# Linear attention on token partitions, the row maxima merged per half and the context rounded by GpSimd, in one fused cross-attention, feed-forward and expert kernel

## The chip, the cores and the metric

One core of one Trainium2 chip runs the kernel. The metric is device time in microseconds (us), the median over executions. The time of the kernel before is the median of three.

## The reference

`x` is 1024 tokens of 128 features, `ctx` 6404 context rows of 128 features; all is float32. Four residual steps follow each other:

```python
x = x + softmax(layernorm(x) @ ctx.T) @ ctx                    # step 0: 1024 x 6404 scores
x = x + ffn(layernorm(x))                                      # step 1: 512 of 1536 hidden units, up to 3 rounds
# ffn: h = relu(x @ Wm.T) on the active units; x = h @ Wp.T; logits of 1536 units from the mean token;
#      the top 512 become the next active set; stop when fewer than 70% of them are new
q, k, v = (layernorm(t @ w) for t, w in ((layernorm(x), wq), (ctx, wk), (ctx, wv)))   # 16 heads of 8
q, k = relu(q) + 1e-6, (relu(k) + 1e-6) * mask
kv = einsum('nd,ne->de', k, v)                                 # per head, summed over the context
att = (q @ kv) / (q @ k.sum(context) + 1e-6)                   # step 2: linear attention, per head
x = x + layernorm(att.reshape(-1, 128) @ dense_w + dense_b)    # heads are laid out before tokens here
g = sigmoid(x_n @ gate_w.T); top 4 of 16 experts, weights normalised                 # step 3
x = x + sum_e w_e * (silu(x_n @ win_e) * (x_n @ vin_e)) @ wout_e + shared expert
```

The `reshape` of step 2 does not undo the head split: a row of 128 values holds one head of 16 tokens, so the values of a token move across partitions before `dense_w`.

## The kernel before

Features lie on the 128 partitions and tokens on the free axis, in two halves of 512 (`j` = 0, 1). The five engines have programs of their own, written in order by hand; semaphores tie them together. Nothing is scheduled by a tool, so an instruction that waits holds back all that stands behind it on its engine.

**Start.** TensorE centres x, ScalarE squares it and takes Ln and Exp for the root (`ln_root`, L575 and L576) and its square (`ln_root_square`, L581), VectorE finishes the layer norm (L854, L860, L865) into `y`. ScalarE rounds `y` to `y_hi` (L668) and the first context group to `c_hi` (L611); matmuls in fp32r (a rounded float32) take hi and lo parts.

**Pass 1** (`body`, `rough`) walks through 10 context groups of 640 rows; for each, 8 tiles of 128 tokens get rough scores on TensorE (L1237) and a maximum over the group on VectorE (`maxima`, L898, 80 in all). Between them TensorE centres the next context group (`differ`) and projects k and v (`project`, L1226), and ScalarE copies these and sums their squares (L638).

**Transition.** VectorE merges the maxima (`row_max`, L904); TensorE clears the accumulators (L1283) and transposes the maxima to a row (L1290, 8 transposes); ScalarE negates that into `y_hi`'s first row (`shift`, L684), where it is added to every score. Before it, ScalarE takes the roots for the norms of k and v (L558 to L560), and VectorE refines them (L908 to L912).

**Pass 2** goes over 51 context tiles: scores (L1302 to L1304), Exp on ScalarE (L691, L692), `e_lo` and `e_sum` on VectorE (L919, L922), weighted sums (L1309 to L1311). Per group ScalarE rounds the context to `cn_hi` (L698), and GpSimd makes `cn_lo` (L504) and scales k and v (L491 to L498).

**Tail.** VectorE divides by `e_sum` (`w`, L941 to L944), adding to `x`; TensorE accumulates k'v over 51 tiles in pieces (`add_kv`, L1340, two instructions of 128x130 a tile) between the steps that the layer norms need: layer norm 1, the 512-unit feed-forward (`raise_tile`, `lower_tile`), `x_ahead` = x + the feed-forward (L953), its centring, layer norms 2 and 3 (of the query). `sum_heads` (L1021 to L1029) makes the per-head k'v and k sums, `queries` the q's (L1036, L1037), `attend` multiplies them (`kv_b`, `k_den`), `attended` divides (L1044 to L1049), `turn` (L1414) and `group` (L1420) move heads before tokens with transposes and copies by ScalarE (L745, L750), then `dense` follows. Interleaved are the logits (`second_layer`, L968) and the ranks: VectorE makes 12 masks `in_front` (L985, L986), TensorE sums them (L1480), and a count decides whether a further round runs (`go_on`, L1084; here it does not). Then come layer norms 4 and 5, the gate, the combine weights `comb`, and 18 expert products (`in_products`, `sum_up`).

## Time and profile before

| | |
|---|---|
| median of three executions | 360.0 us (358.88, 360.0, 360.24) |
| profiled execution, its own time | 360.56 us |
| its span, first to last instruction | 358.7 us |
| start, 0 to 14 | 14 us |
| pass 1, 14 to 77.6 | 63.6 us |
| transition, 77.6 to 84.7 | 7.1 us |
| pass 2, 84.7 to 222.5 | 137.8 us |
| tail, 222.5 to 358.7 | 136.2 us |
| busy: PE, VectorE, ScalarE, GpSimd | 340.8, 271.3, 238.0, 121.1 us |
| mean granted TensorE clock | 0.979 of full |

The span leaves out 1.9 us of the execution's own time. Times of rows count from the span's start. An engine's busy share is a mean over stages: what a stage is worth is read from the instruction that waited in it.

### The profile page before, as it was taken

Reading aid. Unit: us, or ns where it says so; the run is one execution under the profiler, and the core shown is the slowest. Engines: PE = TensorE matmul, PEld = TensorE weight load, DVE = VectorE, ACT = ScalarE, POOL = GpSimd, SP = SyncE. Lnnn points to the kernel's source line nnn. Section 1 sums busy time; section 2 is a strip of 40 time slices with the busy share of each in tenths; the row PEclk is TensorE's granted clock in tenths of the full one; section 3 lists DMA queues with packets and bytes.
Section 4 is the critical chain, followed back from the end, with each engine's and each line's share of the span. In section 5 each row is a group of like instructions: output and inputs, shape, how many; then the busy total and the mean of one; then the engine's idle time right before and its main releaser. Section 6 shows DMA issues by size and latency. Waiting matters only on the chain.

```text
span 358.7 us, 5330 instructions
## 1 busy us (share of the span) xinstructions
PE 340.8 (95%) x1461; PEld 246.3 (69%) x1461; DVE 271.3 (76%) x456; ACT 238.0 (66%) x575; POOL 121.1 (34%) x112
## 2 busy tenths in 40 slices
PE   8999999999999999999999999999997998999994
PEld 5778778756888888888888887644732763767661
DVE  3999999987888988888888899950374886864232
ACT  3998898988878778877878776464346526733220
POOL 5523122217437347296665290000000000006850
PEclk9999999999999999999999999999976989999999
DMA  4121121750303305305113000000000002009901
GB/s 135 37 76 37 37 73 37 251 188 35 110 0 110 110 0 175 104 5 175 70 40 110 9 6 3 0 0 1 2 0 0 2 0 66 1 24 232 221 2 64
DMA packets 10603, 22.83 MB, mean 64 GB/s; under 512 B 2084, under 2 KB 3240, under 8 KB 10584
## 3 DMA queue, kind: packets, MB, share of 16 engines
q1 hardware_dynamic: 10144, 22.44, 20.9%
q10 hardware_dynamic: 440, 0.16, 0.2%
q8 instruction: 8, 0.13, 0.2%
q14 instruction: 11, 0.09, 0.1%
HBM read 15.32 MB, written 0.59 MB: 44 GB/s over the span
## 4 chain that ended last, share of the span: by engine, by line
PE 80%; ACT 10%; DVE 6%; issue 2%; POOL 1%; ACTq 0%; DVEq 0%; POOLq 0%
PE ps L1185 11%; PE ps L1309 7%; PE ps L1310 7%; PE ps L1304 7%; PE ps L1302 6%; PE ps L1303 6%; PE ps L1311 6%; PE ps L1523 4%; PE ps L1237 4%; PE ps L1226 4%; ACT junk L638 4%; PE ps L1340 3%; PE ps L1366 2%; PE ps L1504 2%; PE ps L1502 2%
## 5 line engine op out<-in xcount | busy, mean ns | idle before, releaser
L919 DVE TENSOR_TENSOR e_lo<-ps,e_hi 128x512 fp32r<-128x512 f32 (+1 forms) x102 | 70.0, 686 | 17.2 <-ACT ps L692 17.1
L691 ACT ACTIVATE e_hi<-ps 128x512 fp32r<-128x512 f32 (+1 forms) x102 | 60.6, 595 | 28.8 <-PE ps L1304 28.2
L922 DVE TENSOR_TENSOR e_sum<-ps,e_sum 128x512 f32<-128x512 f32 (+1 forms) x102 | 69.4, 681 | 0.0
L898 DVE TENSOR_REDUCE pmax<-ps 128x1 f32<-128x640 f32 (+1 forms) x80 | 61.9, 822 | 2.0 <-PE ps L1237 1.6
L692 ACT ACTIVATE ps<-ps 128x512 f32<-128x512 f32 (+1 forms) x102 | 60.7, 595 | 0.0
L533 POOL TENSOR_TENSOR e<-z 128x512 f32<-128x512 f32 x15 | 19.0, 1290 | 114.8 <-DMA z<-share_rows 110.7
L1237 PE MATMUL ps<-c_hi,y_hi 128*128 (+2 forms) x160 | 48.9, 387 | 3.8 <-ACT c_hi L611 2.3
L1304 PE MATMUL ps<-y_hi,w_lo 128*128 128x512 f32 x102 | 40.7, 399 | 0.0
L1302 PE MATMUL ps<-y_hi,w_hi 128*128 128x512 f32 x102 | 40.4, 396 | 0.0
L1303 PE MATMUL ps<-y_lo,w_hi 128*128 128x512 f32 x102 | 40.2, 394 | 0.0
L1309 PE MATMUL ps<-e_hi,cn_hi 128*128 128x512 f32 x100 | 39.7, 397 | 0.3 <-DVE e_lo L919 0.2
L1310 PE MATMUL ps<-e_lo,cn_hi 128*128 128x512 f32 x100 | 39.7, 397 | 0.0
L1311 PE MATMUL ps<-e_hi,cn_lo 128*128 128x512 f32 x100 | 38.8, 388 | 0.0
L1237 PEld LDWEIGHTS ps<-c_hi,y_hi 128*128 128x128 f32 x160 | 27.4, 188 | 15.4 <-DVE pmax L898 5.8
L504 POOL TENSOR_TENSOR cn_lo<-c_in,cn_hi 128x640 fp32r<-128x640 f32 x10 | 15.8, 1576 | 62.3 <-ACT cn_hi L698 62.3
L638 ACT ACTIVATE junk<-z 128x128 f32 (+1 forms) x102 | 30.2, 300 | 2.0
L1226 PE MATMUL ps<-w_kv,c_in 128*128 128x256 f32 x102 | 30.8, 383 | 0.0
L473 POOL TENSOR_TENSOR c_lo<-e,c_hi 128x640 f32 (+1 forms) x11 | 16.0, 1458 | 40.5 <-ACT e L616 40.5
L1130 DVE TENSOR_TENSOR z<-ps,c_in 128x512 f32<-128x512 f32 x16 | 11.0, 691 | 21.5 <-PE ps L1504 17.3
L799 ACT ACTIVATE c_in<-ps 128x512 f32<-128x512 f32 x18 | 10.6, 596 | 21.8 <-PE ps L1504 21.8
L1302 PEld LDWEIGHTS ps<-y_hi,w_hi 128*128 128x128 f32 x102 | 19.1, 188 | 5.1 <-issue 0.5
L1309 PEld LDWEIGHTS ps<-e_hi,cn_hi 128*128 128x128 f32 x100 | 18.7, 187 | 5.7 <-DVE e_lo L919 1.2
(231 smaller groups left out, 632.2 us busy)
## 6 DMA issues: line engine op xcount, KB each, us to landing
z<-share_rows SPq DMA_DIRECT2D x16, 256.0 KB, 7.7
c_in<-in_ctxT SPq DMA_DIRECT2D x10, 320.0 KB, 2.9
w_hi<-c_hi SPq DMA_DIRECT2D x10, 320.0 KB, 2.5
w_lo<-c_lo SPq DMA_DIRECT2D x10, 320.0 KB, 3.0
c_in<-in_ctx SPq DMA_DIRECT2D x10, 320.0 KB, 3.4
wm<-in_wmT SPq DMA_DIRECT2D x1, 768.0 KB, 5.0
wp<-in_wpT SPq DMA_DIRECT2D x1, 768.0 KB, 6.1
e<-in_e_win SPq DMA_DIRECT2D x1, 576.0 KB, 3.8
```

Source lines behind the costliest of these rows:

```text
L691: a.activation(e_hi[rows, buf, half(j)], bank, ACT.Exp)
L692: a.activation(bank, bank, ACT.Exp).then_inc(e_ready, 1)
L898: v.tensor_reduce(pmax[:, group, m:m + 1], ps[:, bank:bank + 2, 0:width], AX_XY, ALU.max)\
L919: v.tensor_tensor(e_lo[rows, buf, half(j)], bank, e_hi[rows, buf, half(j)].bitcast(F32), ALU.subtract).then_inc(p_ready, 1)
L922: v.tensor_tensor(e_sum[rows, half(j)], bank, e_sum[rows, half(j)], ALU.add)\
L1237: ins = mm(ps[:, bank + b, 0:width], w, c_hi[:, bass.ds(col, width)], start=True, stop=True)
L1302: mm(out, hi, y_hi[:, half(j)], start=True, stop=False)
L1303: mm(out, hi, y_lo[:, half(j)], start=False, stop=False)
L1304: mm(out, lo, y_hi[:, half(j)], start=False, stop=True).then_inc(s_ready, 1)
L1309: mm(out, hi, e_hi[rows, buf, half(j)], start=False, stop=False)
L1310: mm(out, hi, e_lo[rows, buf, half(j)], start=False, stop=False)
L1311: mm(out, lo, e_hi[rows, buf, half(j)], start=False, stop=stop).then_inc(p_free, 1)
```

## The change

1. Start: on ScalarE `c_hi` goes between the two halves' roots and `y_hi` of half 0 ahead of the second square. `w_dense` is loaded with its rows in another order, by four DMAs behind the table load; its mean (`dense_mean`) is taken by itself.
2. End of pass 1: `row_max` is merged per half; the clearing of the accumulators uses fp32r and sits in pass 1's last steps; the transposes of the maxima use a rounded identity (`ident_r`), in fp32r; GpSimd rounds the context (`cn_hi`) itself (`split_keys`); the roots of the k and v norms come after 4 tiles (`STARTED`) of pass 2.
3. Tail: `x_base` holds the attention's contribution; TensorE accumulates centre(x) and centre(x_base) (`centre_first`, `centre_on`) in place of an addition ahead of it, and GpSimd adds it to x (`x_moved`) and takes half of the relu of k (`kv_relu_rest`). `KV_CUTS` cuts the k'v pieces anew. `sum_heads` stands behind layer norm 2 and the first queries.
4. Attention: `den` and `num` are products with q as the stationary operand (one head row of 64 tokens at a time), so results lie on 64 token partitions; `turn` goes away, `group` has 16 transposes in place of 32, the division is on 64 partitions, 256 and 512 columns.
5. Ranks: GpSimd makes 4 of the 12 masks and the tie mask; the ranks come behind `dense`; layer norm 4 of half 0 stands ahead of the verdict. Layer norm 5 centres `x_base` early and adds `center_g` (centre times gamma) times y. The 14 `keep_busy` matmuls ahead of it are gone. `y_lo` goes to GpSimd, the gate is cut in halves, the last output in quarters.

```diff
-KV_CUTS = (0, 15, 18, 21, 24, 30, 36, 44, TILES)
-KV_FIRST = KV_CUTS[4]
+KV_CUTS = (0, 8, 14, 16, 24, 32, 38, TILES)
+KV_FIRST = 24
...
+            def split_keys(i, u):
+                pool.wait_ge(cn_in[u], i * 16 + 16)
+                pool.wait_ge(p_free, i * 2 * BODY + 2 * GT * u + 4)
+                pool.sem_inc(waited, 1)
+                g.tensor_copy(cn_hi[:, u, :], cn[:, u, :]).then_inc(cn_high[u], 1)
+                pool.wait_ge(cn_high[u], i + 1)
...
+            for j in range(NH):
+                tokens = range(j * LT // NH, (j + 1) * LT // NH)
+                maxima(LC, GROUPS - 1, tokens)
...
+                v.tensor_reduce(row_max[:, tokens[0]:tokens[-1] + 1],
+                                pmax[:, :, tokens[0]:tokens[-1] + 1].rearrange("p g m -> p m g"), AX_X, ALU.max).then_inc(pmax_set, 1)
...
+            def centre_on(k, j, weights, source, way=first):
+                mm(ps[:, LN_BANKS[k][j][0], :], weights[:], source[:, half(j)], start=False, stop=True).then_inc(way["ln"][0], 1)
+            def centre_first(k, j):
+                mm(ps[:, LN_BANKS[k][j][0], :], center[:], x[:, half(j)], start=True, stop=False).then_inc(x_read, 1)
...
+            def attend(way):
+                keep_busy(DEN_BANK, 3)
+                pe.wait_ge(way["q_set"], NH)
+                pe.wait_ge(kv_heads, 2)
+                by_row = q[:].rearrange("p (b n) -> p n b", n=HEADS)
                 for n in range(HEADS):
+                    ins = mm(ps[0:NB, DEN_BANK, n * HEADS:(n + 1) * HEADS], by_row[:, n, :], k_den[:], start=True, stop=True)
+                ins.then_inc(way["den_set"], 1)
+                keep_busy(0, 2)
+                rows = HEADS // len(NUM_BANKS)
+                for c, bank in enumerate(NUM_BANKS):
+                    by_depth = ps[0:NB, bank, :].rearrange("p (d n h) -> p n d h", n=rows, h=HEADS)
+                    for n in range(rows):
+                        ins = mm(by_depth[:, n], by_row[:, c * rows + n, :], kv_b[:].rearrange("p (d h) -> p d h", h=HEADS),
+                                 start=True, stop=True)
+                    ins.then_inc(way["num_set"], 1)
+                    if c % 2 == 1:
+                        keep_busy(0, c + 1)
...
+            group(first)
+            dense(first)
+            variance(4, 0)
+            for f in range(POOL_FIRST):
                 pe.wait_ge(front_set, f + 1)
...
-            dense(first)
-            keep_busy(2, 14)
```

On ScalarE at the start, ahead of pass 1, before (L575, L576, L581 are Ln, Exp and square; `z` is scratch):

```order
L575 ACTIVATE z<-ps,eps 128x512
L576 ACTIVATE z<-z 128x512
L581 ACTIVATE z<-z 128x512
L611 ACTIVATE c_hi<-ps,ident 128x640
L668 ACTIVATE y_hi<-y 128x512
```

and at the same place now, where the second half's three are L641, L642 and L647:

```order
L672 ACTIVATE c_hi<-ps,ident 128x640
L641 ACTIVATE z<-ps,eps 128x512
L642 ACTIVATE z<-z 128x512
L729 ACTIVATE y_hi<-y 128x512
L647 ACTIVATE z<-z 128x512
```

The second half's Ln, Exp and square moved behind `c_hi`, and the square behind `y_hi` of half 0.

On VectorE between the feed-forward and the queries, before (L958, L959 pool the tokens, L1021 to L1029 are `sum_heads`, L963 is r1, L854 to L865 layer norm 2 of half 1):

```order
L958 TENSOR_TENSOR pooled<-pool_sum 128x1
L959 TENSOR_SCALAR pooled<-pooled 128x1
L1021 COPY kv_s<-ps 128x2
L1022 TENSOR_TENSOR junk<-ps,gamma_r 128x128
L1023 SCALAR_TENSOR_TENSOR junk<-beta_r,kv_s,junk 128x128
L1027 TENSOR_TENSOR kv_b<-junk,head_mask 128x16x8
L1029 TENSOR_SCALAR k_den<-head_mask,kv_s 128x16x8
L1066 COPY dense_bc<-ps 128x1
L963 TENSOR_SCALAR r_b<-ps 32x128
L854 SCALAR_TENSOR_TENSOR y<-ps,z 128x512
```

and now (L1079 is the first of `sum_heads`, L908 the first of layer norm 3, L1094 makes the queries):

```order
L1025 TENSOR_SCALAR pooled<-pooled 128x1
L1118 COPY dense_bc<-ps 128x1
L1029 TENSOR_SCALAR r_b<-ps 32x128
L912 SCALAR_TENSOR_TENSOR y<-ps,e 128x512
L918 SCALAR_TENSOR_TENSOR e<-ps,eps,e 128x512
L923 SCALAR_TENSOR_TENSOR y<-e,y 128x512
L908 SCALAR_TENSOR_TENSOR y<-ps,gamma_nh,z 128x512
L918 SCALAR_TENSOR_TENSOR z<-ps,eps,z 128x512
L923 SCALAR_TENSOR_TENSOR y<-z,y 128x512
L1094 TENSOR_SCALAR z<-y,beta_eps 128x512
L1079 COPY kv_s<-ps 128x2
```

`sum_heads`, which waits for the last k'v piece, moved from ahead of r1 and layer norm 2 to behind the first queries.

On TensorE from the last feed-forward product to the first query product, before (L1366 the last lowering product, L1340 `add_kv`, the rows of L1185 by their operands):

```order
L1366 MATMUL ps<-z,wp 128x512 x2
L1340 MATMUL ps<-z 128x130 x20
L1185 MATMUL ps<-z,center 128x512
L1185 MATMUL ps<-y,w_q 128x512
```

and now:

```order
L1440 MATMUL ps<-z,wp 128x512 x2
L1400 MATMUL ps<-z 128x130 x8
L1406 MATMUL ps<-e_sum,center 128x512
L1244 MATMUL ps<-y,w_q 128x512
```

Twelve of the 20 k'v tiles left this place for later ones, and the centring now takes the feed-forward's own sum (`e_sum` holds it) onto an accumulator that has x in it.

On TensorE the attention, before (`turn` is L1414, `group` L1420, the ranks L1477 and L1480):

```order
L1185 MATMUL ps<-c_in,kv_b 128x512
L1414 MATMUL ps<-ident,y 32x128 x16
L1396 MATMUL ps<-ident,e 128x1 x12
L1185 MATMUL ps<-cn_hi,ones_r 128x512 x3
L1414 MATMUL ps<-ident,y 32x128 x16
L1420 MATMUL ps<-ident,z 128x32 x32
L1477 MATMUL ps<-cn_lo,ones_r 128x512
L1480 MATMUL ps<-e_hi,ones_r 128x512 x4
```

and now (`cn_hi,ones_r` are the `keep_busy` products):

```order
L1244 MATMUL ps<-cn_hi,ones_r 128x512 x3
L1481 MATMUL ps<-k_den,z 64x16 x16
L1244 MATMUL ps<-cn_hi,ones_r 128x512 x2
L1488 MATMUL ps<-kv_b,z 64x8x16 x8
L1244 MATMUL ps<-cn_hi,ones_r 128x512 x2
L1488 MATMUL ps<-kv_b,z 64x8x16 x8
L1244 MATMUL ps<-cn_hi,ones_r 128x512 x4
L1498 MATMUL ps<-ident,z 128x64 x16
L1244 MATMUL ps<-z,w_dense 128x512 x2
L1244 MATMUL ps<-z,mean_w 128x512
L1556 MATMUL ps<-e_hi,ones_r 128x512 x4
```

The 32 `turn` transposes and half of `group`'s are gone, and `dense` moved ahead of the ranks.

## Rows read from the trace of the kernel before

**Rows 1.** Windows by stage: busy us (instructions) of each engine, granted clock, DMA, GB/s.

```profile
84.70:222.50 137.80, 137.80 (x592) 110.87 (x592) 123.12 (x199) 109.03 (x207) 74.98 (x56) 1.00 0.20 67
262.00:294.00 32.00, 28.53 (x115) 15.97 (x114) 24.86 (x52) 13.20 (x21) 0.00 (x0) 0.79 0.00 1
```

**Rows 2.** Timeline of ScalarE, start: begin, duration, line, operation [idle before].

```profile
10.53 0.63 ACT L576 ACTIVATE z<-z 128x512 f32<-128x512 f32 x1
11.73 0.78 ACT L611 ACTIVATE c_hi<-ps,ident 128x640 fp32r<-128x640 f32 x1
```

**Rows 3.** Timeline of VectorE, start.

```profile
9.29 0.75 DVE L854 SCALAR_TENSOR_TENSOR y<-ps,y_scale,z 128x512 f32<-128x512 f32 x1 [1.07 <-ACT z L576]
...
13.04 0.69 DVE L865 SCALAR_TENSOR_TENSOR y<-z,y 128x512 f32<-128x512 f32 x1
14.07 1.56 DVE L898 TENSOR_REDUCE pmax<-ps 128x1 f32<-128x640 f32 x2 [0.35 <-PE ps L1237]
```

**Rows 4.** Timeline of TensorE, end of pass 1.

```profile
76.59 1.88 PE L1283 MATMUL ps<-e_sum,center 128*128 128x512 f32 x4
78.40 1.91 PE L1290 MATMUL ps<-ident,row_max 128*1 128x128 f32 x16
...
83.50 0.51 PE L1309 MATMUL ps<-e_hi,cn_hi 128*128 128x512 f32 x1
```

**Rows 5.** Timelines of ScalarE, VectorE and GpSimd, same stretch.

```profile
80.90 0.74 ACT L698 ACTIVATE cn_hi<-c_in 128x640 fp32r<-128x640 f32 x1
...
77.66 0.29 DVE L904 TENSOR_REDUCE row_max<-pmax 128x8 f32<-128x80 f32 x1
82.75 0.69 DVE L919 TENSOR_TENSOR e_lo<-ps,e_hi 128x512 fp32r<-128x512 f32 x1 [2.49 <-ACT ps L692]
...
81.72 1.57 POOL L504 TENSOR_TENSOR cn_lo<-c_in,cn_hi 128x640 fp32r<-128x640 f32 x1 [8.79 <-ACT cn_hi L698]
```

**Rows 6.** Timeline of TensorE, tail, feed-forward to queries.

```profile
252.39 4.63 PE L1340 MATMUL ps<-z 128*128 128x130 f32 x40
256.86 1.02 PE L1185 MATMUL ps<-z,center 128*128 128x512 f32 x2
263.37 3.78 PE L1185 MATMUL ps<-wc,r_b 32*128 32x512 f32 x6 [0.88 <-DVE r_b L963]
267.07 2.08 PE L1185 MATMUL ps<-y,w_q 128*128 128x512 f32 x2
```

**Rows 7.** Timeline of VectorE, tail, same stretch.

```profile
261.66 0.16 DVE L1021 COPY kv_s<-ps 128x2 f32<-128x2 f32 x1 [6.32 <-PE ps L1340]
264.73 0.69 DVE L865 SCALAR_TENSOR_TENSOR y<-z,y 128x512 f32<-128x512 f32 x1
276.17 0.43 DVE L1037 TENSOR_SCALAR c_in<-c_in 128x512 f32<-128x512 f32 x1
```

**Rows 8.** Two windows inside the tail (columns as in rows 1).

```profile
266.00:275.00 9.00, 8.31 (x10) 2.35 (x8) 4.02 (x8) 3.56 (x6) 0.00 (x0) 0.50 0.00 0
289.00:293.00 4.00, 4.00 (x11) 2.89 (x11) 3.62 (x10) 0.00 (x0) 0.00 (x0) 0.57 0.00 0
```

**Rows 9.** Timelines of TensorE and VectorE, attention to layer norm 5.

```profile
284.51 3.71 PE L1420 MATMUL ps<-ident,z 32*128 32x32 f32 x32
293.05 1.88 PE L1185 MATMUL ps<-z,w_dense 128*128 128x512 f32 x4
...
293.25 0.69 DVE L1084 TENSOR_SCALAR_CACHE_REDUCE e<-ps 128x512 f32<-128x512 f32 x1 [0.64 <-PE ps L1480]
306.72 0.69 DVE L865 SCALAR_TENSOR_TENSOR y<-e,y 128x512 f32<-128x512 f32 x1
```

**Rows 10.** Timelines of TensorE and VectorE, experts; GpSimd's lines by form.

```profile
316.23 1.04 PE L1538 MATMUL ps<-ident,comb 128*16 128x128 f32 x8 [0.80 <-DVE comb L1121]
...
353.42 0.69 DVE L1138 TENSOR_TENSOR x<-ps,x 128x512 f32<-128x512 f32 x1 [0.17 <-PE ps L1523]
...
L478 POOL TENSOR_TENSOR y_lo<-y,y_hi 128x512 fp32r<-128x512 f32 x2 | 3.0, 1520 | 6.3 <-ACT y_hi L668 6.3
```

More of the change, by code:

```diff
@@ L58 @@
 EPAIRS = NE * EH // P
[L59 removed]
+NB = L // HEADS
 UNITS = EPAIRS + 1
@@ L403, in pass2_loads @@
                         load_expert_part(parts[u])
-            with sp.Fori(0, EW_AFTER) as i:
+            for i in range(EW_AFTER):
                 pass2_loads(i)
+            sp.wait_ge(diff_lo, GROUPS + 1 + SLOTS)
             assert EW_AFTER * SLOTS * GC >= N_EW
@@ L514, in split_expert_part @@
                 g.tensor_tensor(c_lo[:, cols], e_raw, c_hi[:, cols].bitcast(F32), ALU.subtract).then_inc(expert_split, 1)
-            with pool.Fori(0, EW_AFTER) as i:
+            for u in range(SLOTS):
+                pass2_group(0, u, False)
+            with pool.Fori(1, EW_AFTER) as i:
                 for u in range(SLOTS):
@@ L599, in _ @@
                                                          engine=mybir.EngineType.Activation, ins=[], outs=[]))
+            rows = HEADS // len(NUM_BANKS)
+            for c in range(len(NUM_BANKS)):
+                part = slice(c * rows * DEPTH, (c + 1) * rows * DEPTH)
+                act.dma_start(w_dense[part, :], t["dense_w"][part, :].rearrange("(n d) m -> d n m", n=rows)).then_inc(dense_in, 16)
             act.sem_inc(e_ready, E_CREDIT)
@@ L809, in _ @@
             further_step(1)
-            copy_logits(1)
+            for b in range(FULL // HALF):
+                copy_logits(1, b)
             act.wait_ge(verdict, 2)
@@ L818, in _ @@
                     ln_root_square(k, j, again)
-            for j in range(NH):
-                att_inverse(j, again, link_on)
-            regroup(again, link_on)
+            attention(again, link_on)
             act.br("act_onward")
@@ L1149, in _ @@
             spread_r1(1)
-            logits_max(1, link_on)
+            for b in range(FULL // HALF):
+                bank_maximum(1, b, link_on)
+            logits_max(link_on)
             own_logits(1, link_on)
@@ L1255, in body @@
                         step = ("ppppddpp", "ppppdd--")[u][m]
-                        if step == "d" and not (last and u == 1):
+                        if step == "d" and last and u == 1:
+                            pe.wait_ge(diff_copied, GROUPS + 2)
+                            pe.wait_ge(zeroed, 1)
+                            mm(ps[:, m, :], ones_r[:], e_lo[:, 1, half(m - 4)], start=True, stop=False)
+                        elif step == "d":
                             differ(1 - u, part, i * 16 + 32, i * SLOTS + u + 3)
@@ L1426, in dense @@
                 for j in range(NH):
+                    pe.wait_ge(way["att_in"], j + 1)
                     one(ps[:, LN_BANKS[4][j][0], :], w_dense[:], att[:, half(j)], way["ln"][0])
-                for j in range(NH):
-                    variance(4, j, way)
+            pe.wait_ge(centred, 4)
             pe.wait_ge(ln_out, NH + 1)
```

556 lines of the change are left out of this document (305 added, 251 removed).

## The prediction, made before the changed kernel ran

> **What bounds the kernel now.** I read the windows by stage first, since the engine shares of the whole span mix stages with different limits, then the timelines of each engine around the edits. Pass 2 is TensorE's: it is busy for all of 137.80 us at a granted clock of 1.00, 592 instructions, so 0.233 us for each fp32r product of 512 columns [rows 1]. ScalarE, VectorE and GpSimd have slack there (109, 123 and 75 us busy), so work that the change takes from ScalarE in pass 2 (the rounding of the context, 0.74 us a group, ten groups) is worth nothing by itself. Pass 1 is a loop of VectorE's maxima, TensorE and ScalarE. Its 80 maxima stand in one row behind the last layer norm of the start: the first maximum starts 0.35 us after that norm frees VectorE [rows 3], so a later norm moves all of pass 1. The rest, 14 us of start, 7 of transition and 136 of tail, is chains, where the wait that ends last sets the time. The reader is to look at the brackets: VectorE waits 2.49 us for the first Exp of pass 2 [rows 5], and 6.32 us for the last k'v piece, with the r1 layer and layer norm 2 queued behind that wait [rows 7].
>
> **Start: +0.7.** On ScalarE a pass of 512 columns takes 0.63 and `c_hi` 0.78 [rows 2]. `c_hi` now stands ahead of the second half's Ln and Exp, and its inputs are there when the first square ends, so these two end some 0.75 later. The second square, moved behind `y_hi` of half 0 too, ends about 13.25 where it ended 11.82. VectorE's second layer norm then ends 14.5 to 14.9 in place of 13.73 (13.04 + 0.69) [rows 3]. The first maximum came at 14.07, so 0.4 to 0.8 of the delay passes through. Against it stands that `y_hi` of half 0 comes 0.4 earlier, which only lets TensorE wait for a free bank. `w_dense`, behind the table load, costs three small VectorE instructions ahead of the first layer norm; that one waited 1.07 us anyway [rows 3], which hides some 0.8 of them. If the load lands later than 8, each us late is a us of pass 1. I take +0.7, with 0.3 and 1.5 as ends.
>
> **Transition: -1.7.** Before, the last maximum ended at 77.62 and the weighted sums started at 83.50 [rows 4]: 5.9 us. In it TensorE's clearing (1.88) ran past the end of the maxima, 16 passes of transposes took 1.91 [rows 4], ScalarE had the norms' roots ahead of the shift and 0.74 of `cn_hi` between the shift and the first Exp, and VectorE waited for that Exp until 82.75 [rows 5]. Now the clearing is in idle places of pass 1 and half of the maxima are merged and transposed before the last one comes. The merge costs one more reduction (0.29, half of it new) in VectorE's row [rows 5]. The rest of the chain is one merge of four columns, four transposes (0.12 each by 1.91/16, in place of 16 passes), a shift and a score. The first score can start near 78.7 in place of 80.24, the first `e_lo` near 80.7 in place of 82.75. The bounds: -2.0 is the whole VectorE wait of 2.49 less 0.3 of the extra merge and 0.2 of bank waits; -1.0 keeps only `cn_hi` and a third of the transposes. I take -1.7.
>
> **Inside pass 2: +0.2.** The roots and five small VectorE instructions now stand behind tile 4. They take about 1.3 us of VectorE, where there are (137.8 - 123.1)/50 = 0.3 us of slack a tile [rows 1]. TensorE runs ahead on its scores, so 0 to 0.5 show. GpSimd's rounding is a new instruction ahead of `cn_lo`, 0.6 to 0.8 for 640 columns against 1.57 for `cn_lo` [rows 5]; GpSimd is busy 75 of 138 us, so 10 x 0.7 fit. The first two groups are split before pass 2's scales are due, when GpSimd was idle 8.79 us.
>
> **Tail to the queries: -6.0.** (a) One VectorE pass fewer (0.69) ahead of layer norm 1: -0.65. (b) Between the last feed-forward product and centring 2 stood 40 instructions of `add_kv`, 4.63 us [rows 6], 0.116 each; 16 stay, 1.85. The feed-forward's sum is ready before they end, so -2.7 more, -3.3 in all. (c) VectorE waited for the k'v sum until 261.66, so r1 came at 263.04, TensorE's second layer waited 0.88 for it, and layer norm 2 of half 1 ended at 265.42 [rows 6, 7]. Without `sum_heads` in the way it ends near 260.5: -4.9 in all. (d) From there to the last query 11.2 us passed (to 276.60) [rows 7], 9 of them at a granted clock of 0.50 [rows 8], where a product pair took 2.08 instead of 1.02 [rows 6]. The fall came right after TensorE's waits at 262 to 263. Now 27 k'v tiles (6.3 us) fill this place, and 13 of them and the second layer lie ahead of layer norm 3 of half 1: some 10.1 us at the full clock, -6.0 in all.
>
> **Attention: -5.7 more, then given back in part.** Before, 16.45 us went from the last query to `dense` at 293.05 [rows 9], with two turns, copies on 32 partitions and all ranks ahead of it. Now: three `keep_busy` (0.7); `den`, 32 passes of 16 columns, which no row of before has at this place, between 1.9 and 3.7 (0.116 each, as the transposes of `group`, 3.71/32 [rows 9]), I take 2.8; `num`, 32 passes at 0.116, 3.7; four `keep_busy` between, 0.9; the last division, 0.7; half of 16 transposes, 0.9; a copy, 0.6. That is 10.3, and 10.7 with hand-overs: `dense` near 281.3, -11.7 against before. But the ranks now come behind it. Thirteen products (3.0) start when VectorE has its eight masks, near 284, so the ranks end near 287.3, the verdict (before: 293.25 + 0.9 [rows 9]) near 288.8. TensorE then branches (0.9), centres `x_base` twice (1.9) and adds `center_g` y (0.9); square, variance, Ln, Exp, square and three VectorE passes follow. `y` of layer norm 5, half 0, ends near 298.1 in place of 307.41 [rows 9]: **-9.3**. So of 11.7 some 2.4 go to the verdict that now ends last. `y_lo` on GpSimd takes 1.52 [rows 10] where VectorE took half, hidden by `comb`, for which TensorE waits anyhow (0.80 [rows 10]). The experts keep their pace. The last addition is 256 columns instead of 512: -0.3 to -0.6 of 0.69 [rows 10] and of its transfer, I take -0.5.
>
> **TensorE's clock: +1.0.** Before, the clock fell to 0.57 of full, a mean over 289 to 293 [rows 8], right behind the transposes of `group` [rows 9]; that cost 4 x 0.43 = 1.7 us of TensorE time. The changed kernel has the same kind of work, small products and transposes, ahead of `dense`. I put 1.0 for it, with 0 and 4 as ends, 4 being such a fall from `dense` through the ranks and layer norm 5 (about 9 us of products, less the waits that hide half).
>
> A rule speaks here: the Trainium skill, "TensorE: Matmul & The Clock Gate" (Part 4: PE-mode transpose), says that transposes don't count as busy work for the clock in the way of products, so that the full clock does not engage. The fall at 289 behind 32 transposes agrees, with its 0.57. By the rule alone the fall would reach through `dense` and the ranks, and the sum would be 351.0 - 1.0 + 4.0 = 354.0.
>
> **Sum.** +0.7 - 1.7 + 0.2 - 9.3 - 0.5 + 1.0 = -9.6, against the profiled execution's own 360.56: **351.0 us**. That execution is 0.56 above the median of 360.0, against which it is -2.5%. About 0.5% (1.8 us) is what a measurement of this kernel can tell from no change.
>
> **Rivals.**
> - *The clock stays low.* From the small products on, TensorE runs at half rate through `dense`, ranks, layer norm 5 and the gate. For it: two falls in this very stretch before, and 14 `keep_busy` products that are gone. Against it: 11 new ones inside the attention. Price: 4 to 5 us over a full clock, 354 to 355. The rule above is of this case.
> - *The chains close up.* The verdict is no hindrance, `den` takes 1.9 and the full 2.0 of the transition comes: 351.0 - 1.0 (clock) - 0.9 - 0.3 - 2 of the 2.4 = 346.8. For it: the masks' last VectorE work may end earlier with GpSimd taking five of the thirteen. Against it: VectorE has 4 us of masks behind the divisions.
> - *GpSimd becomes the link.* It must move x, make `x_base`, four masks and `y_lo`; what took VectorE 0.69 takes it 1.5 [rows 10]. Each of three places on TensorE's path that waits for it costs about 0.8: 353.4.
> - *Slower than before.* The context split on GpSimd ends late for every group of pass 2 and TensorE waits in each. It decides from 1.2 us a group on (9.6 over 8 groups). Then 361 or more. For it: GpSimd's split and the scaling of k and v share one row. Against it: rounding and `cn_lo` take 2.3 us of 13.8 a group, and GpSimd waited 8.79 us for `cn_hi` at first and was busy 54% of pass 2 [rows 1, 5].
> - *The verdict takes it back.* The ranks, now behind `dense`, wait for GpSimd's five masks; if these end at 293 in place of 284, the verdict comes when it came before, and layer norm 5 too: 351.0 + 9 = 360. Against it: the masks need VectorE's logits only, and five masks at 1.5 are 7.5 us from about 273 on.
>
> **How the numbers follow.** The forecast (349 to 352.5) 0.50, the clock 0.18, closing up 0.12, GpSimd as the link 0.10, the verdict 0.05, slower 0.05. The range reaches to 346.5 and 355.5: it leaves out the last two cases (0.10) and about 0.08 at the edges of the clock's and of closing up. Faster by over 0.5% are the first four cases, 0.90; within 0.5% the verdict's, 0.05; slower the last, 0.05.
>
> **What would show it.** The first maximum at 14.5 to 14.9; the first `e_lo` 1.4 to 2 us earlier when counted from there; TensorE without gaps in pass 2; `add_kv` of 16 instructions ahead of centring 2; r1 ahead of `sum_heads` and a clock near 1.00 where it was 0.50; 32 `den` passes under 3.7 us; `dense` 11 to 12 us earlier, layer norm 5 some 8 to 9.5 earlier (the start's and the transition's shifts taken off). I am wrong if TensorE waits for `cn_hi` or `cn_lo`, if the clock is at half rate for over 6 us behind the attention, or if `w_dense` holds the first layer norm.

## The result: 355.75 us, half of the forecast gain

| | before | after |
|---|---|---|
| median (4 runs each) | 360.12 us (358.88 to 361.81) | 355.75 us (354.41 to 356.56) |
| profiled execution | 360.56 us, span 358.7 us | 356.56 us, span 354.8 us |
| ratio of times | | 0.9865, 95% interval 0.9835 to 0.9895 |

The change makes the kernel 1.35% faster (4.4 us in the medians, 4.0 us in the profiled pair). The forecast was 351.0, a gain of 9.6 us, with 349 to 352.5 as its main case and 346.5 to 355.5 as its range: 355.75 is outside the main case and 0.25 above the end of the range. The direction and most steps held; the attention took back 4.7 us that the sum had counted as won.

The page of after, by stage (stretch, its us, then for each engine busy us and instructions, granted TensorE clock, DMA share, GB/s):

```profile
80.00:224.00 144.00, 143.81 (x615) 114.37 (x615) 127.52 (x210) 107.98 (x209) 95.49 (x68) 1.00 0.19 64
224.00:270.00 46.00, 45.52 (x186) 25.46 (x186) 23.56 (x40) 25.10 (x43) 7.25 (x5) 1.00 0.00 0
270.00:286.00 16.00, 16.00 (x101) 13.29 (x100) 9.42 (x21) 1.28 (x3) 7.93 (x5) 0.68 0.01 2
```

Pass 2 is TensorE's at a granted clock of 1.00, and in this execution the tail up to 270 is too. The stretch that holds the attention stands out: TensorE has no idle time in 16 us, at a mean clock of 0.68, while VectorE and ScalarE have plenty. A busy TensorE here is not a fast one.

**Start and transition.** VectorE of after, around its first maximum, around the start of the weighted sums, and at the first instruction behind pass 2 (L1002), beside [rows 3, 5]:

```profile
14.06 0.75 DVE L918 SCALAR_TENSOR_TENSOR z<-ps,eps,z 128x512 f32<-128x512 f32 x1 [0.36 <-ACT z L647]
14.84 0.69 DVE L923 SCALAR_TENSOR_TENSOR y<-z,y 128x512 f32<-128x512 f32 x1
15.45 1.64 DVE L960 TENSOR_REDUCE pmax<-ps 128x1 f32<-128x640 f32 x2
...
79.75 0.23 DVE L969 TENSOR_REDUCE row_max<-pmax 128x4 fp32r<-128x40 f32 x1
82.43 0.69 DVE L976 TENSOR_TENSOR e_lo<-ps,e_hi 128x512 fp32r<-128x512 f32 x1 [2.45 <-ACT ps L757]
...
223.70 1.74 DVE L1002 TENSOR_SCALAR z<-z 128x3072 f32<-128x3072 f32 x1
```

The first maximum is 1.38 later (14.07 to 15.45). From the last `row_max` to the first `e_lo` it was 5.09 (77.66 to 82.75) and is 2.68. The bracket in front of that `e_lo` hardly changed (2.49, now 2.45): VectorE still waits as long for its Exp, but the small work that stood between merge and wait is gone. ScalarE of after, where the second half's root now waits its turn:

```profile
7.77 0.60 ACT L635 ACTIVATE z<-ps 128x512 f32<-128x512 f32 x1 [1.04 <-PE ps L1244]
...
10.88 0.80 ACT L672 ACTIVATE c_hi<-ps,ident 128x640 fp32r<-128x640 f32 x1
11.57 0.68 ACT L641 ACTIVATE z<-ps,eps 128x512 f32<-128x512 f32 x1
12.28 0.63 ACT L642 ACTIVATE z<-z 128x512 f32<-128x512 f32 x1
12.82 0.61 ACT L729 ACTIVATE y_hi<-y 128x512 fp32r<-128x512 f32 x1
13.34 0.62 ACT L647 ACTIVATE z<-z 128x512 f32<-128x512 f32 x1
```

Of the 1.38, 0.95 is that the second of the two squares at L635 came at 7.77 in place of 6.82. It waits for TensorE's centring of x, here before and then after:

```profile
3.96 2.82 PE L1185 MATMUL ps<-x,center 128*128 128x512 f32 x4
3.98 3.75 PE L1244 MATMUL ps<-x,center 128*128 128x512 f32 x4
```

It started at the same time and shows the same wait for x (0.52 in both), but its four passes took 3.75 in place of 2.82. A pass at the slow price costs 0.85, as at a clock of 0.50 elsewhere, and at the fast one 0.43; the column of the granted clock shows 1.00 in these first microseconds all the same. Over all the kernels here the centring started between 3.83 and 4.08 and took 2.32 to 3.75, and the square came between 6.3 and 7.8, with the old start and with the new. So this part belongs to the execution and not to the change. The other 0.43 is `c_hi` and `y_hi` ahead of the second half's root and square, for which VectorE waits (0.36 in front of L918, and 0.36 in front of L912 ahead of it).

**Tail.** TensorE of after, from `add_kv` ahead of centring 2 to layer norm 5, beside [rows 6, 9]:

```profile
251.41 1.95 PE L1400 MATMUL ps<-z 128*128 128x130 f32 x16
...
268.57 0.96 PE L1244 MATMUL ps<-cn_hi,ones_r 128*128 128x512 f32 x3
269.80 0.90 PE L1468 MATMUL ps<-ident,e 1*128 1x1 f32 x12 [0.27 <-ACT e L801]
270.63 1.65 PE L1244 MATMUL ps<-cn_hi,ones_r 128*128 128x512 f32 x3
272.21 3.70 PE L1481 MATMUL ps<-k_den,z 128*64 128x16 f32 x32
275.84 1.22 PE L1244 MATMUL ps<-cn_hi,ones_r 128*128 128x512 f32 x2
276.99 3.68 PE L1488 MATMUL ps<-kv_b,z 128*64 128x128 f32 x16
280.60 0.83 PE L1244 MATMUL ps<-cn_hi,ones_r 128*128 128x512 f32 x2
281.36 2.05 PE L1488 MATMUL ps<-kv_b,z 128*64 128x128 f32 x16
283.35 1.20 PE L1244 MATMUL ps<-cn_hi,ones_r 128*128 128x512 f32 x4
284.47 1.97 PE L1498 MATMUL ps<-ident,z 64*128 64x64 f32 x16
286.37 1.98 PE L1244 MATMUL ps<-z,w_dense 128*128 128x512 f32 x4
...
294.61 1.98 PE L1570 MATMUL ps<-c_in,center 128*128 128x512 f32 x4 [1.32 <-DVE go_on L1141]
```

Rows that read `cn_hi,ones_r` are `keep_busy`. Look at the same work at two rates in this one list: 16 passes of `num` took 3.68 and the next 16 took 2.05; three `keep_busy` took 0.96 ahead of the transposes and 1.65 behind them. `den` (16 columns a pass) took 3.70, that is 0.116 a pass. Its windows of the clock:

```profile
266.00:275.00 9.00, 8.73 (x50) 5.59 (x48) 7.27 (x16) 2.92 (x5) 1.61 (x1) 0.76 0.00 0
275.00:280.00 5.00, 5.00 (x25) 4.31 (x25) 1.69 (x3) 0.88 (x2) 5.00 (x4) 0.50 0.01 3
280.00:285.00 5.00, 5.00 (x31) 3.74 (x29) 2.91 (x7) 0.00 (x0) 1.32 (x2) 0.91 0.00 2
285.00:290.00 5.00, 5.00 (x24) 3.09 (x23) 2.69 (x8) 3.13 (x5) 0.00 (x0) 1.00 0.00 0
```

Between full and half rate, (1 - clock) x 2 of a stretch ran at half: 4.3 + 5.0 + 0.9 = 10.2 us. In the same way [rows 8] give 9.0 + 3.4 = 12.4 inside the two windows of before. Both of those are gone, and one inside the attention has come.

### The profile page after: what moved, and what is told of

Read it like the earlier page. It is cut to its first block, busy times and chain, and to the rows that moved or that the text cites. A ratio compares the mean times of both kernels' runs of the same rounds, so it can differ in the third digit from the quotient of the medians.

```text
span 354.8 us, 5272 instructions
## 1 busy us (share of the span) xinstructions
PE 337.9 (95%) x1461; PEld 246.4 (69%) x1461; DVE 264.6 (75%) x448; ACT 226.3 (64%) x560; POOL 157.9 (45%) x136
## 4 chain that ended last, share of the span: by engine, by line
PE 81%; ACT 10%; DVE 5%; issue 2%; ACTq 0%; POOL 0%; POOLq 0%; DVEq 0%
PE ps L1244 11%; PE ps L1369 7%; PE ps L1370 7%; PE ps L1364 7%; PE ps L1362 7%; PE ps L1363 7%; PE ps L1371 6%; PE ps L1617 4%; PE ps L1285 4%; PE ps L1296 4%; ACT junk L699 4%; PE ps L1400 3%; PE ps L1608 2%; PE ps L1606 2%; PE ps L1607 2%
## 5 line engine op out<-in xcount | busy, mean ns | idle before, releaser
L1364 PEld LDWEIGHTS ps<-y_hi,w_lo 128*128 128x128 f32 x102 | 19.1, 188 | 4.7
```

Source lines behind the costliest of these rows:

```text
L1364: mm(out, lo, y_hi[:, half(j)], start=False, stop=True).then_inc(s_ready, 1)
```

## The experiments

All ratios are to the kernel before, run on the same chip; in brackets the 95% interval. Apart from the first two kernels, each edit is made in after.

**The two halves of the change.** `first_pass_alone` is the kernel before with the new start, transition and pass 2; `tail_alone` is the kernel before with the new tail. The first two pieces below are of the one, the last two of the other.

```diff
+            for u in range(SLOTS):
+                split_keys(0, u)
...
-            ln_together(0)
+            for j in range(NH):
+                ln_squares(0, j)
+            ln_root(0, 0)
...
-KV_CUTS = (0, 15, 18, 21, 24, 30, 36, 44, TILES)
+KV_CUTS = (0, 8, 14, 16, 24, 32, 38, TILES)
-NB = HALF // HEADS
+NB = L // HEADS
```

> The kernel before with only the edits up to the end of pass 2 (ScalarE's start order, maxima merged per half, fp32r clearing and transposes, context rounded by GpSimd, roots behind tile 4); w_dense is loaded as before. Theory: the start's reorder costs 0.7 to 0.8 us and the transition gives 2.2 back, so 358.0 to 359.5 against about 360.1 for the kernel before; the first maximum starts at 14.8, not at the 15.45 of the changed kernel, because w_dense is not late here. Rival: the changed kernel's late start comes from the first-pass edits themselves; then the first maximum starts near 15.4 here too and the time is 359.7 to 360.5.

> The changed kernel with the start, pass 1 and pass 2 as before; w_dense is still loaded by four DMAs behind the table load. Theory: the tail gives 3.7 us, less about 0.5 to 1.0 for a late second half of x, so 356.5 to 357.5, and TensorE's clock falls to 0.50 for about 10 us in the attention. Rival (the clock's fall is chance, not the tail's): the clock stays near 1.00 there and the time is about 352.

Measured: 358.39 us, 0.9947 [0.9924, 0.9969], and 357.75 us, 0.9918 [0.9900, 0.9936]. The product of the two is 0.9865, the ratio of the whole change: within these intervals the halves add up. The half that was to bring most, the tail, brings 0.8%. In `first_pass_alone`, which loads `w_dense` as before, the first maximum still came at 15.42, so the expectation's reason for an earlier one is wrong. The attention of `tail_alone` shows `den` across the fall of the clock, TensorE:

```profile
273.72 3.70 PE L1451 MATMUL ps<-k_den,z 128*64 128x16 f32 x32
```

and its windows

```profile
266.00:275.00 9.00, 8.73 (x55) 5.83 (x53) 6.18 (x14) 2.92 (x5) 0.00 (x0) 1.00 0.00 0
275.00:280.00 5.00, 5.00 (x31) 4.31 (x32) 2.07 (x4) 0.88 (x2) 4.41 (x3) 0.50 0.01 3
```

The clock is 1.00 up to 275 and `den` straddles the fall, with 1.3 us ahead of it; it takes the same 3.70 as in after, where all of it lies at half rate. A pass this small costs 0.116 at either clock. Each pass brings a new stationary operand (64 columns of q), and the row of its loads in after is as long as that of the products:

```profile
272.21 3.60 PEld L1481 LDWEIGHTS ps<-k_den,z 128*64 128x64 f32 x32 [0.65 <-issue]
```

It is 3.60 in `columns_after_den` below too, where most of it lies at 1.00. That the load sets the price is likely by this; no run here varied it.

**Is the start held by `w_dense`?** The loads of `w_dense` right behind that of `w_q`, ahead of the others and of the table load on ScalarE.

```diff
+            act.dma_start(w_q[:], t["wq"]).then_inc(w_in, 16)
+            for c in range(len(NUM_BANKS)):
...
+                act.dma_start(w_dense[part, :], ...
+            for dst, name in first_loads[1:]:
```

> The changed kernel with w_dense's four DMAs put back between those of w_q and the mask, ahead of the table load. Theory: the second half of x lands some 0.9 us earlier, the first maximum starts near 14.6 in place of 15.45, and the time is 0.5 to 0.9 below the changed kernel's 355.75. Rival: the four DMAs' place has nothing to do with it (it varies by itself, or the four DMAs cost as much in front); then the second squares start near 7.8 here too, or in some runs of every kernel, and the time stays within 0.4.

Measured: 356.56 us, 0.9885 [0.9867, 0.9904], no gain. The theory fell: the second square of layer norm 0 came at 7.79 in `first_pass_alone`, which keeps the old loads of `w_dense`, and at 6.58 in `tail_alone`, which has the new ones. TensorE's centring of x took 3.75 in the one and 2.68 in the other. In `w_dense_early` it took only 2.53, and yet the first maximum came at 15.24: the issuing of the four loads (3.41) now stands ahead of ScalarE's table load, which started at 5.59 in place of 2.35, and ScalarE's first square came at 6.89. So the loads cost as much in front, as the rival had it.

**Is the start held by the order on ScalarE?** The old order of layer norm 0, with all else of the change.

```diff
+            ln_together(0)
-            for j in range(NH):
-                ln_squares(0, j)
-            ln_root(0, 0)
-            ln_root_square(0, 0)
-            ln_root(0, 1)
-            ln_root_square(0, 1)
```

> The changed kernel with ScalarE's start order as before (both roots and squares, then c_hi and y_hi). Theory (the reorder delays the second layer norm by 0.7 to 0.8 and all of pass 1 with it): counted from ScalarE's second square, the first maximum starts 7.2 to 7.3 us later, as before, in place of 7.6 to 7.7, and the time is 0.3 to 0.8 below the changed kernel's. Rival (the start's delay comes from the landing of x alone): the distance stays the same and the time stays within 0.3.

Measured: 354.75 us, 0.9833 [0.9805, 0.9861]. VectorE of `old_start`:

```profile
13.81 3.78 DVE L962 TENSOR_REDUCE pmax<-ps 128x1 f32<-128x640 f32 x5 [0.34 <-PE ps L1298]
...
77.65 0.22 DVE L971 TENSOR_REDUCE row_max<-pmax 128x4 fp32r<-128x40 f32 x1
80.32 0.69 DVE L978 TENSOR_TENSOR e_lo<-ps,e_hi 128x512 fp32r<-128x512 f32 x1 [2.45 <-ACT ps L759]
```

From the first maximum to the last `row_max` it takes 63.84; before took 63.59, and the 0.25 between them is the additional merge. After took 64.30, so the new order costs 0.43 ahead of the first maximum and 0.46 in pass 1. The nine profiles with the new order lie between 64.21 and 64.30; of the three with the old order and the merge, two have 63.84 and 63.85. The third, `combined_verdict`, has 65.16, with TensorE at half rate from 14.7 to 18.1. In the times the intervals of `old_start` and of the whole change overlap; the rows are the firmer ground. The distance from `row_max` to `e_lo`, 2.67, stays as short as in after: the gain of the transition does not need the reordered start.

**What brings the clock down?** The twelve small transposes of the logits (L1468) stand right ahead of the fall. `columns_after_den` puts them behind `den`.

```diff
+                if way is first:
+                    logit_columns(0)
...
-            logit_columns(0)
```

> The changed kernel with the 12 logit transposes moved from ahead of the attention to behind its den products. Theory (the clock's fall at 270.8 comes of the 12 transposes of one row and the short wait ahead of them, and the half rate costs 4.4 us from there to dense): the clock stays at 1.00 through den, which takes about 2.0 to 2.4 in place of 3.70, and the time falls by 1.5 to 4 to 352 to 354. Rival (den and num cost 0.116 and 0.23 a pass whatever the clock): den stays at 3.7, the time stays within 0.7 of 355.75.

Measured: 354.89 us, 0.9840 [0.9819, 0.9861]. TensorE, and then the windows, of `columns_after_den`:

```profile
270.37 3.70 PE L1481 MATMUL ps<-k_den,z 128*64 128x16 f32 x32 [0.82 <-DVE z L1094]
274.00 1.43 PE L1468 MATMUL ps<-ident,e 1*128 1x1 f32 x12
```

```profile
266.00:273.00 7.00, 6.18 (x35) 4.32 (x35) 5.24 (x11) 2.92 (x5) 0.00 (x0) 0.99 0.00 0
273.00:280.00 7.00, 7.00 (x41) 6.16 (x40) 2.90 (x6) 0.89 (x2) 3.61 (x3) 0.53 0.01 4
```

The clock fell just before 273 (0.99 over the first 7 us leaves 0.1 at half rate), inside `den` and ahead of the transposes at 274.00, and `den` took 3.70 with some 2.5 of it at 1.00. So the theory fell: the transposes of the logits are not needed for the fall, and the second reading of `den`, a fixed price a pass, is right.

**What do the fillers cost?** `keep_busy` was to keep the clock up. `no_keep_busy` takes all of it out of the attention ahead of `group`, save the three ahead of the transposes; `fillers_doubled` doubles what the other takes out.

```diff
-                keep_busy(DEN_BANK, 3)
...
-                keep_busy(0, 2)
...
-                    if c % 2 == 1:
-                        keep_busy(0, c + 1)
```

> The changed kernel without the 11 filler products inside the attention (3 ahead of den, 2 behind it, 2 and 4 between the num products). Theory (they stand on the path, 3.1 us of it at the rates measured, but they bring the clock back at 281): num, group and dense run at 0.50 for longer; num costs 7.2 in place of 5.7, group and dense 1 to 3 more, so the time is within 1.5 of the changed kernel's. Rival (the fillers only cost, the clock comes back by itself after the same stretch): 2.5 to 3 us below the changed kernel.

> The changed kernel with 22 filler products in the attention in place of 11 (6, 4, 4 and 8). Theory (the fillers stand on the path and don't hold the clock; without them the profile was 3.1 us shorter, with a half-rate stretch of 6.8 us, inside the 3.4 to 10.2 us of the runs with them): 1.5 to 3.5 us slower than the changed kernel, ratio 0.991 to 0.996, and the clock falls again. Rival (too few fillers: more would hold the full clock through den and num): the clock stays at 1.00 and the ratio is 0.984 to 0.989.

Measured: 352.82 us, 0.9780 [0.9751, 0.9810], and 359.14 us, 0.9938 [0.9911, 0.9965]. TensorE of `no_keep_busy`, and its window:

```profile
269.69 3.70 PE L1480 MATMUL ps<-k_den,z 128*64 128x16 f32 x32 [0.36 <-DVE z L1094]
273.23 5.88 PE L1486 MATMUL ps<-kv_b,z 128*64 128x128 f32 x32
279.88 1.97 PE L1494 MATMUL ps<-ident,z 64*128 64x64 f32 x16 [0.78 <-DVE z L1107]
281.79 1.98 PE L1244 MATMUL ps<-z,w_dense 128*128 128x512 f32 x4
```

```profile
269.00:280.00 11.00, 9.87 (x71) 9.59 (x71) 7.24 (x15) 0.89 (x2) 7.94 (x5) 0.69 0.01 2
```

Two short waits on VectorE (0.36 and 0.78) take the place of the eleven fillers, and the clock is at half rate for 11 x 0.31 x 2 = 6.8 us, not longer than with them (10.2 in after, 6.8 in `tail_alone`). Windows of `fillers_doubled`:

```profile
266.00:275.00 9.00, 8.73 (x43) 5.97 (x42) 6.53 (x13) 2.84 (x5) 2.45 (x2) 0.67 0.00 0
275.00:280.00 5.00, 5.00 (x27) 4.13 (x27) 0.89 (x2) 0.88 (x2) 5.00 (x4) 0.50 0.01 3
280.00:285.00 5.00, 5.00 (x28) 4.21 (x27) 1.52 (x3) 0.00 (x0) 0.47 (x1) 0.72 0.01 2
```

With twice as many, TensorE is not idle for a moment between 275 and 285, and half rate lasts 5.9 + 5.0 + 2.8 = 13.7 us. The clock fell with none, with eleven and with 22 fillers, so they do not hold it here. They are on the path, and part of them runs at half rate. That more of them lengthen the half rate is not shown: the mean clock of the twelve executions of `fillers_doubled` ranged from 0.980 to 0.994, and the profile is one at 0.981. The two at 0.993 and 0.994 took 356.4 and 356.2 us, the others 358.6 to 360.0.

**Is `den` on the path?** Every pass of `den` twice, the second onto the same result.

```diff
-                for n in range(HEADS):
+                for n in list(range(HEADS)) * 2:
```

> The changed kernel with the 32 den passes issued twice into the same place. Theory (den is on the path at 0.116 a pass, at either rate of the clock): 64 passes take 7.3 to 7.5, dense moves by 3.6 to 3.8 and the time rises by as much, ratio 0.996 to 0.998. Rival (den's passes hide beside the wait for the division, or follow the clock): the time rises by less than 2.

Measured: 359.55 us, 0.9967 [0.9942, 0.9991], 3.8 us above after in the medians. TensorE of `den_twice`:

```profile
272.22 7.22 PE L1481 MATMUL ps<-k_den,z 128*64 128x16 f32 x64
```

64 passes in 7.22 is 0.113 each, 3.5 us more. From the last query to `dense` it is 17.29; `tail_alone`, whose stretch at half rate is as long (6.8), has 14.46. Of the 3.5, 2.8 arrive there, and 0.7 is that more of the half rate now lies in `den`, which it does not slow, and less in the first 16 passes of `num` (2.85 in place of 3.56). So nothing hides `den`. The 3.8 in the medians has chance in it, as the clock of the executions differs too.

**The last queries a place earlier.** `query_early` puts, on TensorE, the variance of layer norm 3's second half ahead of the last piece of k'v and the transposes of the logits behind `den`, and on VectorE the queries' second half ahead of the per-head sums. Ahead of `den` two fillers stand in place of six.

```diff
+            queries(1, first, link)
...
-            queries(1, first, link)
...
-                keep_busy(DEN_BANK, 3)
+                pe.wait_ge(way["q_set"], 1)
+                keep_busy(0, 2)
...
+                if way is first:
+                    logit_columns(0)
...
+            variance(3, 1)
             add_kv(6)
-            variance(3, 1)
...
-            keep_busy(DEN_BANK, 3)
-            logit_columns(0)
```

> The changed kernel with the variance of layer norm 3, half 1, ahead of the last 13 k'v tiles on TensorE, both queries ahead of the per-head sums on VectorE, the logit transposes behind den, and two fillers on another bank in place of six ahead of den. Theory (den waited for the queries, which waited for the k'v tiles): den starts near 268.9 in place of 272.2, dense moves by 3 to 3.4 and so does the end: 352 to 353. Rival (the verdict, not dense, ends last): dense moves but layer norm 5 moves by less than half of that, 354 or more.

Measured: 354.83 us, 0.9827 [0.9796, 0.9858], 1.4 us below after by the ratio's 0.4%, with intervals that overlap. Counted from the first query on VectorE (263.24 in after, 263.85 here), TensorE starts `den` 2.8 earlier (270.04, in after 272.21) and `dense` 1.9 earlier (285.06, in after 286.37), where 3 to 3.4 was expected. The transposes now stand between `den` and `num`, and of the 1.9 some 0.9 may be the shorter half rate (6.8 in place of 10.2), which is what it is worth between after and `tail_alone`.

**VectorE beside GpSimd.** In after one VectorE instruction of layer norm 5 took double. VectorE and then GpSimd of after:

```profile
302.53 0.69 DVE L923 SCALAR_TENSOR_TENSOR y<-e,y 128x512 f32<-128x512 f32 x1
...
305.32 1.48 DVE L923 SCALAR_TENSOR_TENSOR y<-e,y 128x512 f32<-128x512 f32 x1
```

```profile
304.95 1.29 POOL L589 TENSOR_TENSOR y_lo<-y,y_hi 128x512 fp32r<-128x512 f32 x1 [23.64 <-ACT y_hi L848]
```

`y_lo_behind` starts GpSimd's `y_lo` only when layer norm 5 is done, and TensorE takes the second half's gate products ahead of the first that need `y_lo`.

```diff
+                if j == 0:
+                    pool.wait_ge(ln_out, 5 * NH + 2)
...
+                    if n == 0:
+                        gate_products(1)
...
-                if n == 1:
-                    gate_products(1)
```

> The changed kernel with GpSimd's first y_lo held until VectorE's last layer norm has ended, and the second half's gate products ahead of the first lo products on TensorE. Theory (GpSimd beside it stretches VectorE's instruction, 1.48 in place of 0.69): the last instruction of layer norm 5 takes 0.69 and comb is ready 0.6 to 1.3 earlier counted from there; the time falls by 0.5 to 1. Rival (the long row is a slip of the record): the row stays long or the time stays within 0.3.

Measured: 356.09 us, 0.9868 [0.9838, 0.9897], no difference to after. VectorE of `y_lo_behind`:

```profile
305.05 0.69 DVE L925 SCALAR_TENSOR_TENSOR y<-e,y 128x512 f32<-128x512 f32 x1
...
307.15 1.30 DVE L1164 TENSOR_SCALAR gate<-gate 128x64 f32<-128x64 f32 x1 [0.26 <-ACT gate L853]
```

The slow row is back at 0.69, and another one beside GpSimd, 0.19 for the first half's, is at 1.30. The collision moved. From `y` of layer norm 5 to the transposes of `comb` on TensorE it is 9.18 in place of 9.34 in after (8.82 before). It is shown as a cost of the instruction, of which this edit saves the kernel 0.2 at most.

**All together.** `combined` has the old start, no fillers in the attention or right ahead of it, the early queries with the logits' transposes behind `den`, and the later `y_lo`. `combined_verdict` also takes the first half of layer norm 4 in three steps, so that the verdict's product stands ahead.

```diff
-            layer_norm(4, 0)
+            ln_scaled(4, 0)
+            ln_error(4, 0)
+            ln_refined(4, 0)
```

> The changed kernel with four edits at once: ScalarE's old start order, no fillers inside the attention or right ahead of it, the query chain ahead of the last k'v tiles (logit transposes behind den), and GpSimd's y_lo behind layer norm 5. By the separate runs (ratios 0.983, 0.978, 0.983, 0.987 against 0.9865) and if the gains add: 0.9865 - 0.003 - 0.0085 - 0.004 = 0.971, some 350 us. Rival (the query's gain is partly the fillers' gain, since both shorten the wait ahead of den): 0.974 to 0.977.

> The same with the two verdict instructions ahead of the last instruction of layer norm 4, half 0. Theory (behind dense the verdict ends last: TensorE waits for it before layer norm 5): TensorE's centring of x_base starts 0.5 to 0.7 earlier and the time falls by as much against the combined kernel. Rival (layer norm 4 itself ends last): no change, or up to 0.9 more.

Measured: 352.11 us, 0.9765 [0.9725, 0.9805], and 351.87 us, 0.9739 [0.9693, 0.9785]. Both beat before and after. Neither can be told apart from `no_keep_busy` at 0.9780 [0.9751, 0.9810] alone, nor from each other: leaving out eleven fillers is the edit whose worth stands out, and what the others add to it is not shown in the times. The rows show one of them: TensorE takes up `x_base` 7.80 behind the start of `dense` in `combined_verdict` and 8.27 in `combined`, and the 0.47 reaches `y` of layer norm 5 (16.42 and 16.89).

## Why the prediction was half right

**Held.** Times are those of the profiled pair, so the slow centring of x (0.95) is in them.

- *Transition.* Forecast -1.7, bounded by -2.0; it was -2.4 (5.09 to 2.68), or -2.2 with the additional merge of 0.25, which the forecast counts here. The bound was wrong, since it limited the gain to VectorE's wait, and what shrank was the time ahead of that wait.
- *Start.* Forecast +0.7; the order costs 0.43 + 0.46 = +0.9, the size that `old_start` gives back in its rows. The forecast 14.5 to 14.9 for the first maximum holds only less the 0.95 (15.45 was measured).
- *Inside pass 2.* Forecast +0.2; from the first `e_lo` to the first VectorE instruction behind pass 2 (L1002) it is 141.23 before (82.75 to 223.98) and 141.27 after (82.43 to 223.70). GpSimd's rounding costs nothing on the path, and the rival that ends slower is out.
- *Tail to layer norm 2.* Forecast -4.9; its last `y` went from 265.42 to 260.51. Less the 0.28 that the first pass gave, it is -4.6. `add_kv` is 16 passes in 1.95 in place of 40 in 4.63, and the clock is 1.00 up to 270, where [rows 8] have 0.50. That is partly luck of the execution: in four other kernels with the new tail (`old_start`, `query_early`, `den_twice`, `combined_verdict`) the clock was at half rate for 3.4 us between 223 and 230. From the first instruction behind pass 2 to the first query they took 41.23 or 41.24, the other seven with the whole change 39.53 to 39.56.
- *From `dense` to layer norm 5.* Forecast 16.8 with the ranks and the verdict between; it was 16.85 (286.37 to 303.22). The verdict took its place on the path as forecast: TensorE waits 1.32 for `go_on` ahead of L1570. What held the verdict was another link, though. The forecast had the ranks wait for VectorE's masks; they ran right behind `dense` and ended at 292.43, and the verdict (293.00) stood behind layer norm 4 on VectorE without a wait of its own. `combined_verdict` moves it ahead and gains the 0.47. So the closeness of the number is partly luck. The rival in which the ranks wait for GpSimd's masks is out, and so is the one in which GpSimd becomes the link: TensorE's products never stand idle for GpSimd in the tail of after.

**Failed: the step "Attention: -5.7 more, then given back in part", in its 10.7 from the last query to `dense`.** It took 15.36 (271.01 to 286.37), 4.7 more:

| term | forecast | measured | over |
|---|---|---|---|
| `den`, 32 passes | 2.8 | 3.70 | 0.9 |
| `num`, 32 passes | 3.7 | 3.68 + 2.05 | 2.0 |
| fillers: seven in the sum, eleven in the kernel | 1.6 | 3.2 | 1.6 |
| the rest | 2.6 | 2.7 | 0.1 |

The 3.2 of the fillers is the difference to `no_keep_busy`, in which the same distance is 12.15. Before `den` 1.15 of it lie, between `den` and `num` 1.24, and 0.83 from the start of `num` to `group`. The sum had left out four of the eleven, those that stand behind the second half of `num`, and part of the others ran at half rate. Against `tail_alone`, which is at half rate as long as `no_keep_busy`, the difference is 2.3 (14.46); the other 0.9 is the longer half rate of after. `den` was put at the middle of two bounds; both `tail_alone` and `den_twice` show the upper one, a fixed price of 0.113 to 0.116 a pass at either clock, which ends the rival in which `den` takes 1.9 and the chains close up. So `dense` came 6.4 earlier (6.68 less the first pass's 0.28) where 11 to 12 was forecast, and `y` of layer norm 5 3.9 where 8 to 9.5 was. For `num` the price of a transposition was taken: 128 columns cost 0.128 at the full rate and 0.23 at half.

**Failed: the step "TensorE's clock: +1.0", which put its price behind `group`.** The half rate came ahead of it. From rows at both rates, it is an estimate of 1.6 in `num` (3.68 - 2.05) and 0.7 + 0.5 + 0.1 in the fillers (1.65 - 0.96, 1.22 - 0.73, 0.83 - 0.73), 2.9 in all, inside the bounds of 0 to 4 but at another place, and counted into the 4.7 above. At least 1.5 of it is shown: `old_start` has the same attention with 3.4 us at half rate in place of 10.2, and takes 13.86 from the last query to `dense` in place of 15.36. Behind `group` it was 0: the windows after 285 are at 1.00, and the transposes of `group` took 1.97 for 16.

That last row bears on the rule weighed ahead of the result. The Trainium skill, "TensorE: Matmul & The Clock Gate" (Part 4: PE-mode transpose), does not count transposes as busy work for the clock. Here the clock went up to 1.00 at 280.9, 3.6 us ahead of sixteen of them, and stayed there through them, and in `columns_after_den` it fell ahead of the twelve. So the fall behind `group` that was worked out from the rule did not come; whether transposes count is not settled, as in before the clock fell within a microsecond behind 48 of them (the second `turn` and `group`). The time of 354.0 that the rule gave is near what was measured, but the place is another. The rival "the clock stays low" is wrong in the same way, as `dense`, ranks and layer norm 5 ran at 1.00; its 354 to 355 is near the result by chance.

**Failed, small: the end.** From `y` of layer norm 5 to the end of the span it is 51.29 before and 51.58 after, where -0.5 was forecast. The step that failed is `y_lo` on GpSimd "hidden by `comb`". Up to the transposes of `comb` it is 9.34 in place of 8.82, and TensorE waits 1.58 for `comb` in place of 0.80: VectorE's row at 1.48 beside GpSimd stands on the way. From there to the end it is 42.24 in place of 42.47, so 0.2 of the 0.5 came. How much of the 0.5 ahead of `comb` is the collision is not shown, as `y_lo_behind` only moved it.

By the sum: forecast -9.6, measured -4.0, and the difference of 5.6 is 0.5 of the first pass (+0.7 - 1.7 + 0.2 = -0.8 forecast, -0.28 measured, with the slow centring of x in it; without its 0.95 it would be -1.2), 0.3 in the tail to layer norm 2, 0.4 from there to the queries (10.50 where 10.1 was forecast), 4.7 in the attention less the 1.0 of the clock's own term, and 0.8 at the end, 5.7 with the rounding.

**Open.** Why the clock falls inside the attention is not shown. It fell between 268 and 276 in every profile of a kernel with the new attention, each time while TensorE ran products of one or 16 columns: inside or at the end of the transposes of the logits in after, `w_dense_early`, `y_lo_behind` and `fillers_doubled`, inside `den` in the other eight. There it ran from 3.4 us at half rate (`old_start`) to 13.7 (`fillers_doubled`). No profile was free of it, so the whole 2.9 stays an estimate, and no kernel without these small products was run. Each profile is one execution, and the mean clock differs between those of one kernel: the four of after have 0.981 to 0.990, and the profiled one 0.982.

## What to carry to other kernels

Price small products by the passes, not by their columns: 32 passes of 16 columns cost here as much as 29 of 128 at the full clock (3.70 / 0.128). A filler that is to hold the clock must be tried without: it costs its own time on the path, and at half rate up to twice that. When a chain is cut, look for the one behind it (here the verdict) and count its own wait, as the forecast did (16.8, and 16.85 came).

## What the runs showed of the hardware

- A product of 16 columns in float32 took 0.113 to 0.116 us a pass at the granted clock of 1.00 and of 0.50 alike; of 128 columns 0.128 and 0.23.
- Half rate came while TensorE was busy without a gap (after, 275 to 280: 5.00 of 5.00 us busy, clock 0.50), so a full busy column in the windows does not tell that the clock is held. In all twelve profiles with the new attention it fell during products of one or 16 columns.
- VectorE's elementwise row with two operands in SBUF took 1.48 in place of 0.69 beside a GpSimd instruction of 1.29 that had started 0.37 ahead of it. The Trainium skill, "GPSIMD Engine Reference" (8. Key points), says that the two engines share their way to SBUF and get in each other's way when VectorE reads two inputs from there. The trace agrees: 305.32 + 1.48 ends 0.56 after GpSimd's 306.24, about the time that the row takes by itself. The same line took 1.58 in layer norm 2 (at 252.80, beside GpSimd's 1.27 from 252.56), and TensorE waited 0.21 behind it.
- The four passes that centre x at the start took 2.32 to 3.75 us over the profiles here, from starts that lie within 0.25 of each other, and moved a square on ScalarE from 6.3 to 7.8: about a microsecond of any profiled pair is not the change's.
- 3.4 us at half rate at the start of the tail cost 1.7 us (41.23 in place of 39.55 to the first query). The mean clock varies between executions of one kernel, and the time with it: of the twelve of `first_pass_alone`, the six at 0.989 took 357.5 to 358.6 us and the four at 0.974 to 0.979 took 359.5 to 361.3.
